# Attention and top-k routing on one core: groups of two batches, scores over all 128 rows, and another order of the engines' work

## The chip, the core and the metric

The kernel runs on one core of a Trainium2 chip. The metric is device time in microseconds (us) from start to end of one execution. Times below are those of this one core.

## The reference, cut to what matters

All arrays are float32. `x` is 64 batches of 750 time steps by 32 features; each batch becomes 92 tokens of 128 values. Then comes one attention layer with 8 heads of 16, and one product-key layer that picks 16 of 256 pairs per token and head.

```python
def reference(x, ...):
    h = tok_ref(x, tok_W, tok_b)                        # (64, 92, 128)
    h = h + attn_ref(_layernorm(h), Wq, bq, Wk, bk, Wv, bv, Wo, bo)
    h = h + ffn_ref(_layernorm(h), W_q, keys, down_embed, up_embed)
    return h

def tok_ref(x, W, b):                                   # patches of 16 steps, stride 8
    patches = x[:, idx, :].reshape(batch, 92, 512)
    return einsum('bpf,df->bpd', patches, W) + b

def attn_ref(x, ...):                                   # 8 heads of 16
    scores = einsum('bhqd,bhkd->bhqk', Q, K) * 0.25
    ctx = einsum('bhqk,bhkd->bhqd', softmax(scores), V)
    return merge(ctx) @ Wo + bo

def ffn_ref(x, ...):                                    # 8 heads, 64 keys on each of 2 sides
    sim = einsum('pbnhd,hkpd->pbnhk', q, keys)
    sx, ix = top_k(sim[0], 16)
    sy, iy = top_k(sim[1], 16)
    scores, pk_idx = top_k((sx[..., :, None] + sy[..., None, :]).reshape(b, n, 8, 256), 16)
    h = gelu(einsum('bnd,bnhkd->bnhk', x, down_embed[pk_idx]))
    return einsum('bnhk,bnhkd->bnd', softmax(scores) * h, up_embed[pk_idx])
```

`pk_idx` indexes positions of the 256 sums, so only 50 fixed rows of the two tables (those that can be among the best 16 of two sorted lists) are ever used. Both kernels rely on that.

## The kernel before

**Work.** Attention is done per *unit*: four (batch, head) pairs of 92 queries by 92 keys; there are 128 units. A unit is a row of steps on several engines. TensorE computes `scores`; VectorE (`row_max`) takes the negated row maximum from PSUM; ScalarE (`exps`) makes four exponentials; TensorE transposes them (`probs_T`); ScalarE copies (`copy_pT`); TensorE multiplies by the values (`values`, with a column of ones that gives the row sum). Four units fill a `ctx_raw` buffer (ScalarE `copy_ctx`), VectorE inverts the row sums (`invert_sums`) and GpSimd scales (`normalise`).

**Groups.** `SIZES = [2] * 3 + [4] * 14 + [2]` batches per group, 18 groups; a group of four batches has eight units. For each group a *front* (`front_tok`, `front_center`, layernorm on GpSimd, `front_xnT`, `front_q`, `front_k`, `front_v`) makes q, k, v, and a *tail* (`tail_ctxT`, `tail_h2`, `tail_center`, layernorm on GpSimd, `tail_xn2T`, `down`) makes the input of the second layer. The tokens are also cut into 46 *tiles* of 128. Per tile TensorE makes two halves of similarities (`sim`); VectorE does a first top-k (`first_topk`, six blocks of eight instructions) and, once GpSimd has formed the 50 sums per head (`sums`), a second one (`second_topk`, eight blocks of four). So there are 46 x 14 = 644 blocks. The *late* part of a tile is then softmax and weights on GpSimd (`denominators`, `select`, `weights`, `weigh`, ending in `u`), and `late_uT` and `late_out` on TensorE, in sets of three tiles.

**Scores.** Four strips of 32 rows of q and k hold two heads each. k is kept twice, once with the even heads' rows zeroed and once with the odd ones', so a matmul over 32 rows gives two heads at once; a unit is one strip of two batches:

```python
r = 32 * strip
for i in range(2):
    b = 2 * pair + i
    last = mm(S[j % 2][0:NP, 2 * i * NP:2 * (i + 1) * NP], qT[g % 2][r:r + 32, b * NP:(b + 1) * NP],
              kT[g % 2][r:r + 32, b], start=True, stop=True)
```

**Order.** Every engine has one instruction queue, written out by hand, and runs it in order; semaphores tie the queues together. TensorE's loop (L504 and on) issues the scores two units ahead (`scores(g, n + 2)`, which waits for the exponentials of the unit two before it), then `probs_T(j)` and `values(j - 1)`, and then the front, tail and late steps that eight positions of a group assign to this unit. VectorE spreads the 14 blocks of each tile of set g over the units of group g + 2, with the row maxima between them:

```python
TOPK_IN = {g + 2: SETS[g] for g in range(GROUPS)}
```

Where a position has no similarity half, `keep_warm` issues a matmul of 512 columns whose result nobody reads. SyncE (SP) issues the loads of x and the stores of the output.

Of the kernel before, what the change touches and what calls it, by code (L numbers as in the profile page):

```python
# [6 lines left out]
ALU = mybir.AluOpType  # L7
# [6 lines left out]
DM = 128  # L14
# [8 lines left out]
SIZES = [2] * 3 + [4] * 14 + [2]  # L23
GROUPS = len(SIZES)
B0 = [sum(SIZES[:g]) for g in range(GROUPS + 1)]
UNITS = [2 * n for n in SIZES]
U0 = [2 * b for b in B0]
MAXB = max(SIZES)

TOKENS = BATCH * NP  # L30
NT = TOKENS // 128
SETS = [list(range(B0[g] * NP // 128, B0[g + 1] * NP // 128)) for g in range(GROUPS)]
TS = max(len(s) for s in SETS)
SET_OF = {t: s for s, tiles in enumerate(SETS) for t in tiles}
RING, GRING = 2, 4
XRING = 4
SLOT = {t: TS * (s % RING) + t - SETS[s][0] for t, s in SET_OF.items()}
PREV = {t: max([u for u in range(t) if SLOT[u] == SLOT[t]], default=-1) for t in range(NT)}


TOPK_IN = {g + 2: SETS[g] for g in range(GROUPS)}
LAST_STEP = GROUPS + 1
DVE_FRONT, DVE_TAIL = 3, 1


LATE = [list(s) for s in SETS[:-1]] + [[t] for t in SETS[-1]]
LATE_OF = {t: k for k, tiles in enumerate(LATE) for t in tiles}
LATE_IN = {g: [g - 3] for g in range(3, LAST_STEP)}
LATE_IN[LAST_STEP] = list(range(GROUPS - 2, len(LATE)))
LATE_BEFORE = [sum(len(LATE_IN.get(h, [])) for h in range(g)) for g in range(LAST_STEP + 2)]  # L50


def sims_in(g, pos):

    at = {6: (g - 1, 0, 0), 7: (g - 1, 0, 1), 1: (g - 2, 1, 0), 2: (g - 2, 1, 1), 3: (g - 2, 2, 0), 4: (g - 2, 2, 1)}
    if pos in at:
        s, i, k = at[pos]
        if 0 <= s < GROUPS and i < len(SETS[s]):
            return SETS[s][i], k


def sims_until(g, pos):

    return sum(1 for h in range(g + 1) for p in range(8) if sims_in(h, p) and (h, p) < (g, pos))


def parts_of(g):

    parts = []
    for t in TOPK_IN.get(g, []):  # L70
        parts += [("first", t, i) for i in range(6)]
        if t:
            parts += [("second", t - 1, i) for i in range(8)]
    return parts


def slot_after(part, later):

    for g in range(LAST_STEP):
        parts = parts_of(g)  # L80
        if part in parts:
            count = UNITS[g] if g < GROUPS else 8
            n = (parts.index(part) + 1) * count // max(len(parts), 24) + later
            while g < LAST_STEP and n >= (UNITS[g] if g < GROUPS else 8):
                g, n = g + 1, n - (UNITS[g] if g < GROUPS else 8)
            return g, n


CAND_EXP_AT = {t: slot_after(("first", t, 5), 3) for t in range(SETS[-1][0])}
TOP_EXP_AT = {k: slot_after(("second", tiles[-1], 5), 1) for k, tiles in enumerate(LATE)}  # L90
# [34 lines left out]
C_END = C_COL + 7  # L125
COL_B, COL_BQ, COL_BK, COL_BV, COL_BO, COL_ME, COL_MO = range(7)
# [8 lines left out]
def build(nc, x, wpack, qkpack, up, out):  # L135
    out_rows = out.rearrange("b p d -> (b p) d")

    with ExitStack() as ctx:
# [14 lines left out]
        cols = sb("cols", [128, 7])  # L153
        w_sim = sb("w_sim", [128, NSIM])
        w_down = sb("w_down", [128, NC])
        w_up = sb("w_up", [NC, DM])
        bk_even = sb("bk_even", [128, 1])
        bk_odd = sb("bk_odd", [128, 1])
# [3 lines left out]
        xT = [sb(f"xT{i}", [128, MAXB, 2, NSEG]) for i in range(XRING)]  # L162
        hT = sb("hT", [128, TOKENS])
        h2T = sb("h2T", [128, TOKENS])

        hc = sb("hc", [NP, MAXB, DM])
        ss = sb("ss", [NP, MAXB])
        var = sb("var", [NP, MAXB])
        rstd = sb("rstd", [NP, MAXB])
        junk = sb("junk", [128, 2, MAXB, DM])  # L170
        power = sb("power", [128, MAXB])
        xn = sb("xn", [NP, MAXB, DM])
        xnT = sb("xnT", [128, MAXB * NP])
        qT = [sb(f"qT{i}", [128, MAXB * NP]) for i in range(2)]
        kT = [sb(f"kT{i}", [128, MAXB, 2, NP]) for i in range(2)]
        vx = [sb(f"vx{i}", [NP, MAXB, HEADS, PV]) for i in range(2)]
# [5 lines left out]
        ctx_tok = sb("ctx_tok", [NP, MAXB, DM])  # L182
        ctxT = sb("ctxT", [128, MAXB * NP])
        hc2 = sb("hc2", [128, TS, DM])
        ss2 = sb("ss2", [128, TS])
        var2 = sb("var2", [128, TS])
        rstd2 = sb("rstd2", [128, TS])
        xn2 = sb("xn2", [128, TS, DM])

        NS = TS * RING  # L190
        xn2T = sb("xn2T", [128, NS, 128])
# [27 lines left out]
        u = sb("u", [128, NS, NC])  # L219
        uT = sb("uT", [NC, TS, 128])  # L220
# [4 lines left out]
        FB = [F0, F1]  # L225

# [7 lines left out]
        bk_ready = sem("bk_ready")  # L234
# [9 lines left out]
        q_ready, k_ready, v_ready = sem("q_ready"), sem("k_ready"), sem("v_ready")  # L244
# [25 lines left out]
        def cols_of(g):  # L270
            return slice(B0[g] * NP, B0[g + 1] * NP)
# [4 lines left out]
        def slots(tiles):  # L276
            return slice(SLOT[tiles[0]], SLOT[tiles[-1]] + 1)

        def gslots(tiles):
            at = TS * (SET_OF[tiles[0]] % GRING) - SETS[SET_OF[tiles[0]]][0]  # L280
            return slice(at + tiles[0], at + tiles[-1] + 1)

        def slot_of(pos, count):

            return pos * count // 8
# [903 lines left out]
```

## Time and profile before

| | |
|---|---|
| median of 3 runs | 820.01 us (809.92 to 828.73) |
| the profiled execution | 808.69 us, of which its span (first to last instruction) is 806.7 us |
| mean granted TensorE clock | 0.80 of 2.4 GHz |
| busy | TensorE 666.6 us, VectorE 608.6 us, ScalarE 438.8 us, GpSimd 406.5 us |
| the chain that ended last | TensorE 39%, VectorE 29%, GpSimd 19%, waits of unnamed cause 10%, ScalarE 3% |

Busy is the union of an engine's instructions. Two instructions of one engine overlap in time (one is still being written when the next starts), so the price of one in a row of its kind is the distance from start to start, not its own duration. In the rows, PE is TensorE, PEld its weight loads, DVE VectorE, ACT ScalarE, POOL GpSimd. A float32 matmul is shown as two instructions, so "x4" in a row of the timeline is two matmuls.

### The profile page before, as it was taken

Reading aid. Unit: us, or ns where it says so; the run is one execution under the profiler, and the core shown is the slowest. Engines: PE = TensorE matmul, PEld = TensorE weight load, DVE = VectorE, ACT = ScalarE, POOL = GpSimd, SP = SyncE. Lnnn points to the kernel's source line nnn. Section 1 sums busy time; section 2 is a strip of 40 time slices with the busy share of each in tenths; the row PEclk is TensorE's granted clock in tenths of the full one; section 3 lists DMA queues with packets and bytes.
Section 4 is the critical chain, followed back from the end, with each engine's and each line's share of the span. In section 5 each row is a group of like instructions: output and inputs, shape, how many; then the busy total and the mean of one; then the engine's idle time right before and its main releaser. Section 6 shows DMA issues by size and latency. Waiting matters only on the chain.

```text
span 806.7 us, 16459 instructions
## 1 busy us (share of the span) xinstructions
PE 666.6 (83%) x3486; PEld 452.2 (56%) x3486; DVE 608.6 (75%) x5360; ACT 438.8 (54%) x1329; POOL 406.5 (50%) x940
## 2 busy tenths in 40 slices
PE   7897798999989888979999989999898894584404
PEld 5664555666666655756676757666665662352202
DVE  2124141748998966997999999999985799779973
ACT  2334645636847564856585858585845582342301
POOL 1012133352747373737584849494837382466472
PEclk9797977858979797987797989797969795656555
DMA  5000000000000100000000000000000000000000
GB/s 140 20 20 19 1 21 1 23 1 23 2 26 2 30 2 12 20 26 2 11 21 18 14 21 2 11 2 11 2 11 2 11 2 8 0 10 2 11 1 16
DMA packets 9887, 11.65 MB, mean 14 GB/s; under 512 B 970, under 2 KB 7676, under 8 KB 9724
## 3 DMA queue, kind: packets, MB, share of 16 engines
q1 hardware_dynamic: 9644, 10.35, 4.7%
q14 instruction: 71, 0.58, 0.2%
q8 instruction: 28, 0.46, 0.2%
q10 hardware_dynamic: 144, 0.26, 0.1%
HBM read 7.59 MB, written 3.01 MB: 13 GB/s over the span
## 4 chain that ended last, share of the span: by engine, by line
PE 39%; DVE 29%; POOL 19%; issue 10%; ACT 3%; POOLq 0%; DVEq 0%; ACTq 0%
DVE sims L813 9%; DVE best L816 6%; PE ps L377 6%; PE ps L333 6%; POOL cand L1051 5%; DVE best L811 5%; PE ps L398 4%; POOL wnorm L1094 3%; PE ps L464 3%; PE ps L465 3%; PE ps L446 3%; PE ps L385 3%; PE ps L441 3%; POOL wsum L1101 2%; DVE left L838 2%
## 5 line engine op out<-in xcount | busy, mean ns | idle before, releaser
L845 DVE TENSOR_REDUCE negm<-ps 92x4 f32<-92x368 f32 x128 | 66.7, 523 | 137.0 <-PE ps L377 136.1
L813 DVE MATCH_REPLACE8 sims<-best,sims 128x64 f32<-128x64 f32 x736 | 143.7, 207 | 0.0
L619 ACT ACTIVATE probs<-ps,negm 92x92 f32<-92x92 f32 x512 | 128.8, 336 | 21.8 <-DVE negm L845 21.5
L1051 POOL TENSOR_TENSOR cand<-less 128x32 f32<-128x32 f32 (+5 forms) x506 | 124.1, 284 | 9.2 <-POOL less L1038 8.0
L377 PE MATMUL ps<-kT,qT 32*92 32x184 f32 x512 | 108.8, 362 | 12.6 <-ACT probs L619 11.4
L377 PEld LDWEIGHTS ps<-kT,qT 32*92 32x92 f32 x512 | 68.7, 169 | 73.6 <-issue 54.8
L441 PE MATMUL ps<-w_sim,xn2T 128*128 128x512 f32 x184 | 109.8, 686 | 0.0
L398 PE MATMUL ps<-vx,probsT 92*92 92x17 f32 x1024 | 108.4, 240 | 0.0
L398 PEld LDWEIGHTS ps<-vx,probsT 92*92 92x92 f32 x1024 | 106.7, 180 | 0.1
L811 DVE MAX8 best<-sims 128x8 f32<-128x64 f32 x736 | 98.3, 208 | 3.7 <-ACT sims L671 3.7
L1061 POOL TENSOR_TENSOR ctx_tok<-ctx_raw,rl 92x256 f32<-92x256 f32 x31 | 19.2, 619 | 157.0 <-DVE rl L852 157.0
L816 DVE MAX8 best<-sims 128x8 f32<-128x64 f32 x736 | 98.1, 209 | 0.0
L1038 POOL TENSOR_TENSOR less<-best 128x256 f32<-128x256 f32 x46 | 28.2, 613 | 96.5 <-DVE best L816 96.1
L385 PE MATMUL ps<-ident,probs 92*92 92x92 f32 x512 | 72.4, 269 | 3.4 <-ACT probsT L626 3.4
L671 ACT ACTIVATE sims<-ps 128x512 f32<-128x512 f32 x92 | 55.0, 598 | 33.4 <-PE ps L441 32.7
L385 PEld LDWEIGHTS ps<-ident,probs 92*92 92x92 f32 x512 | 47.8, 134 | 44.3 <-issue 39.1
L333 PE MATMUL ps<-xT,w_tok 128*128 128x368 f32 (+1 forms) x144 | 69.3, 649 | 0.0
L626 ACT ACTIVATE probsT<-ps 92x368 f32<-92x368 f32 x128 | 62.0, 484 | 11.1 <-PE ps L385 10.8
L838 DVE MATCH_REPLACE8 left<-top,left 128x49 f32<-128x49 f32 x368 | 66.4, 193 | 0.0
L833 DVE MATCH_REPLACE8 left<-top,cand 128x42 f32<-128x42 f32 x368 | 63.6, 185 | 0.0
L457 PE MATMUL ps<-ident,u 128*50 128x128 f32 x46 | 10.3, 329 | 61.8 <-POOL u L1110 61.2
L813 DVE MATCH_VALUE_LOAD sims<-best,sims 128x8 f32 x736 | 57.9, 79 | 0.0
(118 smaller groups left out, 1203.7 us busy)
## 6 DMA issues: line engine op xcount, KB each, us to landing
xT<-x_dram SPq DMA_DIRECT2D x14, 372.0 KB, 3.1
out_dram<-out_sb SPq DMA_DIRECT2D x12, 192.0 KB, 2.0
sims<-qkpack_dram SPq DMA_DIRECT2D x1, 768.0 KB
xT<-x_dram SPq DMA_DIRECT2D x4, 186.0 KB, 4.4
out_dram<-out_sb SPq DMA_DIRECT2D x3, 128.0 KB, 1.8
w_tok<-wpack_dram ACTq DMA_DIRECT2D x1, 256.0 KB, 3.5
w_att<-wpack_dram SPq DMA_DIRECT2D x1, 256.0 KB, 4.4
out_dram<-out_sb SPq DMA_DIRECT2D x4, 64.0 KB, 1.5
```

The costliest lines, as they stand in the source:

```text
L333: last = mm(W0[:, 0:SIZES[g] * NP], w_tok[:, c, :], xT[g % XRING][:, 0:SIZES[g], c % 2, c // 2:c // 2 + NP], start=(c == 0), stop=(c == NC ...
L377: last = mm(S[j % 2][0:NP, 2 * i * NP:2 * (i + 1) * NP], qT[g % 2][r:r + 32, b * NP:(b + 1) * NP], kT[g % 2][r:r + 32, b], start=True, sto ...
L385: last = tr(PT[0:NP, i * NP:(i + 1) * NP], probs[j % 2][:, i, :], ident[0:NP, 0:NP])
L398: last = mm(CT[0:NP, at:at + PV], probsT[j % 2][:, i, :], vx[g % 2][:, 2 * pair + b, h, :], start=True, stop=True)
L441: mm(FB[k][:], xn2T[:, SLOT[t], :], w_sim[:, k * HALF:(k + 1) * HALF], start=True, stop=True).then_inc(sim_ps, 1)
L619: last = run(probs[j % 2][:, i, :], S[j % 2][0:NP, i * NP:(i + 1) * NP], ACT.Exp, bias=negm[:, j % 8, i:i + 1])
L811: last = dve.max(best[:, at, p, h, 0:8], src)
L813: last = dve.match_replace(out=src, in_to_replace=best[:, at, p, h, 0:8], in_values=src, imm_value=TAKEN)
L816: last = dve.max(best[:, at, p, h, 8:16], src)
L838: last = dve.match_replace(out=left[:, at, h, 1:], in_to_replace=top[:, at, h, 8:16], in_values=left[:, at, h, 1:], imm_value=TAKEN)
L845: dve.tensor_reduce(negm[:, j % 8, :], S[j % 2][0:NP, 0:4 * NP].rearrange("p (j k) -> p j k", j=4), AX_X, ALU.max, negate=True).then_inc(m ...
L1051: last = tt(dst, sx, sy, ALU.add)
```

## The change

1. All groups have two batches (32 groups of four units). Each front and tail step has half the columns and is issued about twice as often. The late steps still go in sets of three tiles, by a table of their own (`LATE_AT`).
2. Scores are one matmul per unit over all 128 rows: k is laid out per head (`kT[128, batch, head, key]`, zero outside the 16 rows of its head), so one batch and four heads come from 368 columns. For the first four groups VectorE writes all of this layout (eight instructions a group). From group 4 on ScalarE copies k once into `k_all`, and SP issues eight DMAs a group that place the heads' rows (`place_k`), the zeros staying from before.
3. One table of positions replaces the per-group one: iteration j of every engine's loop belongs to unit j and has positions 2j and 2j + 1. With the constants below `START` works out to 16: TensorE issues `probs_T` and `values` in the second half of an iteration up to unit 15, and directly behind the scores from unit 16 on.
4. VectorE's first 636 blocks go at one rate of 636 / 128 = 4.97 a unit from iteration 16 on (up to 20 of them earlier, as their data come), and end in iteration 143, 16 after the last unit. The last tile's second top-k, eight blocks, follows.
5. The `keep_warm` matmuls are gone from the loop. `u` and `w_up` are padded to 128.

```diff
-SIZES = [2] * 3 + [4] * 14 + [2]
-TOPK_IN = {g + 2: SETS[g] for g in range(GROUPS)}
+NB = 2
+GROUPS = BATCH // NB
+UNITS = 2 * NB
...
+TOK, CENTER, XNT, K, Q, V = 0, 1, 3, 4, 5, 6
+CTXT, H2, CENTER2, XN2T = 13, 14, 15, 18
+SIM_AT = ((19, 20), (22, 23))
...
+RATE = len(BLOCKS) / LAST_UNIT
+FIRST_AT = [0] + [14 * t - 8 for t in range(1, NT)]
+SIMS_DONE = [(SIM_POS[t, 1] + 5) // 2 for t in range(NT)]
+START = min(j for j in range(9, 20) if all(j + FIRST_AT[t] // RATE >= SIMS_DONE[t] for t in range(NT)))
+EAGER = 20
+def blocks_until(j):
+    ready = max([14 * t + 6 for t in range(NT) if SIMS_DONE[t] <= j], default=0)
+    steady = max(0, min(len(BLOCKS), int(RATE * (j - START + 1))))
...
+            def place_k(g):
+                n = NB
+                sp.wait_ge(k_copied, g + 1)
+                wait(sp, s_ps, UNITS * (g - 1))
+                for h in range(HEADS):
+                    rows = slice(DK * h, DK * h + DK)
+                    sp.dma_start(kT[g % 2][rows, 0:n, h, :], k_all[rows, 0:n, :]).then_inc(k_placed[g % 2][h // 4], 16)
...
             def scores(g, n):
-                r = 32 * strip
-                for i in range(2):
-                    b = 2 * pair + i
-                    last = mm(S[j % 2][0:NP, 2 * i * NP:2 * (i + 1) * NP], qT[g % 2][r:r + 32, b * NP:(b + 1) * NP],
-                              kT[g % 2][r:r + 32, b], start=True, stop=True)
-                last.then_inc(s_ps, 1)
+                        pe.wait_ge(k_placed[g % 2][half], 64 * ((g - DVE_FRONT) // 2 + 1))
                 wait(pe, exp_ready, j - 1)
+                mm(S[j % 2][0:NP, 0:4 * NP], qT[g % 2][:, b * NP:(b + 1) * NP], kT[g % 2][:, b, 4 * half:4 * half + 4, :],
+                   start=True, stop=True).then_inc(s_ps, 1)
...
+            for j in range(LAST_POS // 2 + 1):
+                if j + 2 < LAST_UNIT:
+                    scores((j + 2) // UNITS, (j + 2) % UNITS)
+                for pos in (2 * j, 2 * j + 1):
+                    if pos % 2 == (j < START):
+                        if j < LAST_UNIT:
+                            probs_T(j)
+                        if 0 < j <= LAST_UNIT:
+                            values((j - 1) // UNITS, (j - 1) % UNITS)
...
-                        if front and not half and (pos % 2 if g < 2 else pos):
-                            if g == 0 and n >= 2:
-                                pe.wait_ge(wsim_ready, 2)
-                            wait(pe, sim_ready, sims_until(g, pos))
-                            keep_warm(F1, 512)
```

**TensorE, about three units in the middle of the kernel.** The first piece is from before (`ps<-kT,qT` scores, `ps<-ident,probs` transposes, `ps<-vx,probsT` values, `ps<-w_sim,xn2T` a half of the similarities, `ps<-ident,xn` transposes behind a layernorm, `ps<-xnT,w_att` q or k, `ps<-warm` the matmul that nobody reads).

```order
L441 MATMUL ps<-w_sim,xn2T 128x512
L352 MATMUL ps<-xnT,w_att 128x368
L377 MATMUL ps<-kT,qT 92x184 x2
L385 MATMUL ps<-ident,probs 92x92 x4
L398 MATMUL ps<-vx,probsT 92x17 x4
L424 MATMUL ps<-ident,xn 128x128 x3
L357 MATMUL ps<-xnT,w_att 128x368
L446 MATMUL ps<-warm 128x512
L385 MATMUL ps<-ident,probs 92x92 x4
L398 MATMUL ps<-vx,probsT 92x17 x4
L432 MATMUL ps<-w_down,xn2T 128x50 x3
```

The same engine and part of the kernel in the changed one, two units:

```order
L451 MATMUL ps<-kT,qT 92x368
L458 MATMUL ps<-ident,probs 92x92 x4
L471 MATMUL ps<-vx,probsT 92x17 x4
L503 MATMUL ps<-ctxT,w_att 128x184
L504 MATMUL ps<-hT,ident 128x184
L414 MATMUL ps<-ident,xn 128x92 x2
L509 MATMUL ps<-center,h2T 128x128 x2
L419 MATMUL ps<-xnT,w_att 128x184
L451 MATMUL ps<-kT,qT 92x368
L458 MATMUL ps<-ident,probs 92x92 x4
L471 MATMUL ps<-vx,probsT 92x17 x4
```

Scores are one matmul of 368 columns instead of two of 184, the group's own steps have 184 columns and two parts instead of 368 and four, and more of them fall between two units' scores.

**VectorE, in the middle of the kernel.** Before (`negm<-ps` is a row maximum, `rl<-ctx_raw` is `invert_sums`, the rest are blocks of the two top-k):

```order
L811 MAX best<-sims 128x8 x16
L813 MATCH_REPLACE sims<-best,sims 128x64 x16
L816 MAX best<-sims 128x8 x8
L852 RECIPROCAL rl0<-ctx_raw0 92x16
L845 TENSOR_REDUCE negm<-ps3 92x4
L816 MAX best<-sims 128x8 x8
L831 MAX top<-cand8 128x8 x8
L833 MATCH_REPLACE left<-top,cand 128x42 x8
L845 TENSOR_REDUCE negm<-ps2 92x4
```

And in the changed kernel:

```order
L869 TENSOR_REDUCE negm<-ps 92x4
L876 RECIPROCAL rl<-ctx_raw 92x16
L862 MATCH_REPLACE left<-top,left 128x49 x8
L835 MAX best<-sims 128x8 x16
L837 MATCH_REPLACE sims<-best,sims 128x64 x8
L869 TENSOR_REDUCE negm<-ps 92x4
L837 MATCH_REPLACE sims<-best,sims 128x64 x8
L840 MAX best<-sims 128x8 x16
L855 MAX top<-cand 128x8 x8
L869 TENSOR_REDUCE negm<-ps 92x4
```

`invert_sums` moves from just ahead of a row maximum, with a unit's blocks before it, to directly behind one, with that unit's blocks after it.

**SP, from group 4 on.** In the changed kernel the queue that held loads and stores alone now has eight small DMAs per group:

```order
L362 DMA kT<-k_all 16x2x92 x8
L348 DMA xT<-x_dram 128x372
L362 DMA kT<-k_all 16x2x92 x8
L354 DMA out_dram<-out_sb 128x3x128
L348 DMA xT<-x_dram 128x372
```

A group's placing stands behind the load, and in some groups the store, of the position before it.

## Rows read from the trace of the kernel before

**Rows 1.** The profile page: busy time per engine, and the clock in 40 slices.

```profile
PE 666.6 (83%) x3486; PEld 452.2 (56%) x3486; DVE 608.6 (75%) x5360; ACT 438.8 (54%) x1329; POOL 406.5 (50%) x940
PEclk9797977858979797987797989797969795656555
```

**Rows 2.** Busy time by stage: window, length, engines (instructions), granted clock, DMA share, GB/s.

```profile
0.00:93.00 93.00, 77.47 (x390) 53.91 (x390) 21.65 (x100) 34.83 (x116) 13.97 (x37) 0.85 0.17 43
93.00:387.00 294.00, 266.38 (x1413) 180.35 (x1413) 215.55 (x1882) 180.12 (x557) 143.49 (x337) 0.83 0.05 13
387.00:580.00 193.00, 182.96 (x1057) 127.05 (x1056) 192.14 (x1732) 134.49 (x409) 128.44 (x291) 0.88 0.04 12
580.00:687.00 107.00, 86.31 (x471) 59.72 (x469) 87.31 (x778) 59.62 (x178) 55.26 (x128) 0.79 0.02 6
687.00:806.00 119.00, 53.52 (x162) 31.13 (x160) 91.94 (x871) 29.76 (x72) 65.30 (x150) 0.59 0.02 7
```

**Rows 3.** The source line of the row maximum: durations, first and last start.

```profile
L845 DVE TENSOR_REDUCE negm<-ps x128: 466/536/541, 14.8 to 687.4; 92x4 f32<-92x368 f32 x128
```

**Rows 4.** Timeline of VectorE: start, duration, instruction.

```profile
485.39 0.54 DVE L845 TENSOR_REDUCE negm<-ps 92x4 f32<-92x368 f32 x1
485.84 0.98 DVE L836 MAX8 top<-left 128x8 f32<-128x49 f32 x8
```

**Rows 5.** Timeline of VectorE near the end.

```profile
787.30 0.74 DVE L831 MAX8 top<-cand 128x8 f32<-128x20 f32 x8 [6.06 <-POOL left L1051]
```

**Rows 6.** Timeline of TensorE in a stretch at full clock.

```profile
495.34 0.86 PE L377 MATMUL ps<-kT,qT 32*92 32x184 f32 x4
496.13 0.52 PE L385 MATMUL ps<-ident,probs 92*92 92x92 f32 x4
...
497.45 0.78 PE L357 MATMUL ps<-xnT,w_att 128*128 128x368 f32 x2
498.07 1.02 PE L446 MATMUL ps<-warm 128*128 128x512 f32 x2
498.93 0.48 PE L385 MATMUL ps<-ident,probs 92*92 92x92 f32 x4
...
507.58 0.87 PE L377 MATMUL ps<-kT,qT 32*92 32x184 f32 x8
```

**Rows 7.** Timeline of TensorE in the first groups of two batches.

```profile
45.69 1.50 PE L333 MATMUL ps<-xT,w_tok 128*128 128x184 f32 x8
...
50.91 0.57 PE L412 MATMUL ps<-ctxT,w_att 128*128 128x184 f32 x2
51.32 0.47 PE L413 MATMUL ps<-hT,ident 128*128 128x184 f32 x2
...
68.50 4.26 PE L333 MATMUL ps<-xT,w_tok 128*128 128x368 f32 x8
```

**Rows 8.** Timeline of TensorE around a fall of the clock.

```profile
430.07 0.84 PE L457 MATMUL ps<-ident,u 128*50 128x128 f32 x3 [1.81 <-POOL u L1110]
430.83 1.54 PE L377 MATMUL ps<-kT,qT 32*92 32x184 f32 x8
```

**Rows 9.** Groups of instructions on GpSimd: total, mean ns, idle before.

```profile
L1021 POOL TENSOR_TENSOR rstd<-var,power 92x4 f32<-92x4 f32 x14 | 14.5, 1033 | 1.2
L1021 POOL TENSOR_TENSOR rstd<-var,power 92x2 f32<-92x2 f32 x4 | 2.8, 709 | 0.3
```

**Rows 10.** SP's queue at the start, and DMA issues with time to landing.

```profile
1.16 0.42 SPq L307 DMA_DIRECT2D cols<-wpack_dram  x1
1.63 0.42 SPq L308 DMA_DIRECT2D center<-wpack_dram  x1
...
xT<-x_dram SPq DMA_DIRECT2D x4, 186.0 KB, 4.4
```

More of the change, by code:

```diff
@@ L20 @@
 EPS = 1e-5
-SIZES = [2] * 3 + [4] * 14 + [2]
[L24 to L28, printed above, removed]
+NB = 2
+GROUPS = BATCH // NB
+UNITS = 2 * NB
+LAST_UNIT = UNITS * GROUPS
 TOKENS = BATCH * NP
 NT = TOKENS // 128
[L32 to L35, printed above, removed]
@@ L50 @@
[L50 to L74, printed above, removed]
@@ L77, in slot_after @@
[L77 to L90, printed above, removed]
+GCOLS = NB * NP
@@ new lines, with front_at, sooner, tail_at @@
+SIM_AT = ((19, 20), (22, 23))
+EARLY_TAILS = 2
+def front_at(pos, part):
+    for f in range(1, GROUPS):
+        at = K if f < EARLY_FRONTS and part in (Q, V) else part
+        if pos == 8 * f - (12 if f == 1 else 13) + at:
+            return f
+def sooner(g):
+    return 2 if g < EARLY_TAILS else 0
+def tail_at(pos, part):
+    for g in range(GROUPS):
+        if pos == 8 * g + part - sooner(g):
+            return g
+SIMS = {8 * g + at - sooner(g): (t, k) for g in range(GROUPS) for i, t in enumerate(SETS[g]) for k, at in enumerate(SIM_AT[i])}
@@ new lines, with slot_after @@
+END = min(j for j in range(300) if blocks_until(j) == len(BLOCKS)) + 1
+def slot_after(what, t, i):
+    if t == NT - 1 and what == "second":
+        return END
+    i = BLOCKS.index((what, t, i))
+    return min(j for j in range(END) if blocks_until(j) > i)
+CAND_EXP_AT = {2 * slot_after("first", t, 5) + (8 if t < NT - 2 else 3): t for t in range(NT)}
+TOP_EXP_AT = {2 * slot_after("second", tiles[-1], 5) + 5: k for k, tiles in enumerate(LATE[:-1])}
+INVERT_DEN_AT = {slot_after("second", tiles[-1], 5) + 3: k for k, tiles in enumerate(LATE[:-2])}
@@ new lines, with late_positions, take @@
+WEIGHTS_AT = {2 * slot_after("second", tiles[-1], 5) + 12: k for k, tiles in enumerate(LATE[:-2])}
+def late_positions():
+    used, at = set(), {}
+    def take(pos):
+        while pos in used or not (pos % 8 in (0, 3) or pos > 8 * GROUPS + 20):
+            pos += 1
+        used.add(pos)
+        return pos
+    wish = []
+    for k, tiles in enumerate(LATE):
+        wish.append((8 * SET_OF[tiles[-1]] + 19, 0, "down", k))
+        if k < len(LATE) - 2:
+            wish.append((2 * slot_after("second", tiles[-1], 5) + 15, 1, "uT", k))
+    for at_least, _, what, k in sorted(wish):
+        at[take(at_least)] = (what, k)
+        if what == "uT":
+            at[take(at_least + 1)] = ("out", k)
+    return at
@@ L93, in late_end @@
+LATE_AT = late_positions()
+SUMS_AT = {2 * slot_after("first", t, 5) + 5: t for t in range(NT)}
+DEN_AT = {2 * slot_after("second", tiles[-1], 5) + 7: k for k, tiles in enumerate(LATE[:-2])}
+LAST_POS = max(max(LATE_AT) + 2, 2 * END + 2)
 def late_end(t):
@@ L388, in values @@
             def values(g, n):
-                pair, strip, j = n // 4, n % 4, U0[g] + n
+                b, half, j = n // 2, n % 2, UNITS * g + n
                 pe.wait_ge(pT_ready, j + 1)
@@ L792, in _ @@
+            exp_top(len(LATE) - 1)
+            for k in (len(LATE) - 2, len(LATE) - 1):
                 late_uT(k)
```

754 lines of the change are left out of this document (343 added, 411 removed).

## The prediction

> **What bounds the kernel now.** I read the table of stages first [rows 2]. The reader is to see one engine after another at its limit. From 387 to 580 us VectorE is busy 192.14 of 193 us: it alone sets the pace. That stage is five groups of eight units with 15 tiles, 38.6 us a group, 4.83 us a unit. TensorE is nearly as full there, 182.96 us. From 93 to 387 us, seven groups or 56 units, VectorE is idle 78 us of 294 and TensorE is busy 266 of 294 at a mean clock of 0.83; the pace is 294 / 56 = 5.25 us a unit. From 687 to 806 us no unit is left (the last row maximum starts at 687.4 [rows 3]) and for 119 us VectorE works off the top-k that lags behind, busy 91.94 us.
>
> So the total is VectorE's work plus its idle time: 608.6 us busy [rows 1] and 198 us idle, of which 71 lie before 93 us, 78 until 387, 1 until 580, 20 until 687 and 27 after. The profiled execution took 808.7 us, 2 more than its span, 11 less than the median of three and 1 less than the fastest of them. I sum against the profiled one, put nothing on top for the median, and leave those 11 us to the range.
>
> **VectorE in the changed kernel.** No top-k instruction goes or comes. Its price: in 387 to 580 us, 40 row maxima at 0.45 us from start to start (485.39 to 485.84 [rows 4]) are 18 us, 15 reciprocals some 2.6 us (an estimate at under 0.2 each), and the other 171.5 us are 15 x 14 blocks, 0.817 us each. The new rate of 4.97 blocks costs 4.06 us a unit; with a row maximum (0.45) and the reciprocals (0.06) VectorE needs **4.57 us a unit**. The old 4.83 was no dearer work: it was three tiles in eight units, where now the tiles are spread evenly and the lag is 16 units. The early part gets 32 instructions that lay out k, once, in a stage where VectorE is idle 71 us; that idle time hides them. If it didn't, they would cost at most one row maximum's price each, 14 us.
>
> **TensorE in the changed kernel.** Before, it was busy 182.96 / 5 = 36.6 us per eight units [rows 2]. Per eight units the change takes away one `keep_warm`, 498.07 to 498.93, 0.86 us [rows 6]. Scores: two strip matmuls take 495.34 to 496.13, 0.79 us; one of 368 columns is like 497.45 to 498.07, 0.62 us [rows 6], at most 0.70. But once per group the old scores of two units, on two different strips, stood next to each other and together took 0.87 us, no longer than one unit's 0.86 [rows 6]; that overlap is lost. So 7 x 0.79 = 5.5 becomes 8 x 0.66 = 5.3, a gain of 0.2. Halved groups: a token step of 184 columns takes up to 1.50 us [rows 7], twice that is 3.0, against 8 x 0.31 = 2.5 for 368 columns; four single matmuls (q, k, and the two of h2) go from 0.62 to twice 0.41 (50.91 to 51.32 [rows 7]), 0.8 more. Sum: 36.6 - 0.9 - 0.2 + 0.5 + 0.8 = **36.8 us per eight units, 4.60 a unit**, at the same share of slow clock. That is as much as VectorE's 4.57: the two are level, and whatever TensorE waits for comes on top.
>
> The small-K row of the Trainium skill (TensorE: Matmul & The Clock Gate, "Why this matters for your kernels") speaks against the new scores: matmuls of few rows on distinct row groups run concurrently, and one alone costs what a full one does. The pair at 507.58 agrees with the first half. By that page alone the columns would cost the same before and after and only the overlap would be lost, 0.8 us per eight units, so about 11 us over the kernel where my rows give a gain of 3.
>
> **TensorE's waits.** In 387 to 580 us it is idle 10 us, 2.0 per eight units. Each group has its round trips through ScalarE and GpSimd (layernorm of the front, of the tail, `ctx_tok`), and there are now two groups per eight units. GpSimd's part of one hardly shrinks: the power in the layernorm takes 709 ns for two batches against 1033 for four [rows 9]. So I take twice the idle time, 4 us per eight units: 40.8 / 8 = 5.1 us a unit. Against it stands that scores run two units ahead, `invert_sums` now stands ahead of a unit's blocks instead of behind them, and the transposes and values directly behind the scores reach `copy_ctx` sooner; the wait for `ctx_tok` should shrink. Bounds: below, VectorE's 4.57; above, the 5.25 of the stage from 93 to 387 us with the 0.25 a unit that doubled waits add, 5.5. I take **5.0**, nearer to the sum.
>
> **The clock.** A wait of 1.81 us for `u` at 430.07 was followed by scores at 1.54 us where the same pair took 0.87 at full clock [rows 6, 8]. So a wait costs about 1.8 times every later step for as long as the low clock (1.2 GHz) lasts. Most `keep_warm` matmuls stood in the early groups; their loss could lower the clock there. I price it inside the 5.0 and the bound 5.5.
>
> **The new DMAs.** k goes through SP: eight issues a group at 0.47 us from start to start (1.16 to 1.63 [rows 10]), and a landing of up to 4.4 us, the longest in the table [rows 10]. The first four, which the group's first unit needs, have landed 1.9 + 4.4 = 6.3 us after k is copied, all eight after 8.2. k is copied about midway in the unit after its matmul, some 1.5 units or 7.5 us before the first scores need it, the second half of the heads one unit later. So they are hidden, with 1 us to spare in the worst case. What they displace on SP, loads of x four groups ahead and stores, nobody waits for soon.
>
> **The sum.** Early part: the first row maximum starts at 14.8 us [rows 3]. A two-batch group from token step to token step took 68.50 - 45.69 = 22.8 us [rows 7], 5.7 a unit, with three `keep_warm` (2.6 us) in it that are gone: 5.05. VectorE's steady rate starts in earnest at iteration 20, as the first 20 blocks are done by then: 15 + 20 x 5.05 = 116 us. Iterations 20 to 127: 108 x 5.0 = 540. Iterations 128 to 143 have only blocks: 16 x 4.06 = 65. The last tile: before, from its second top-k (787.30 [rows 5]) to the end of the span 19.4 us; I take 19. Sum 740 us, and 2 around the span: **742 us**.
>
> Where the 66 us come from: the lag after the last unit, 119 us, becomes 84; the middle's uneven rate and starved stage give the other half.
>
> **Rivals.**
> (a) *TensorE and its round trips set the pace throughout.* The low clock and GpSimd's longer queue keep VectorE waiting as in 93 to 387 us. At 5.5 us a unit: 116 + 594 + 65 + 21 = 796 us; at 5.25, 769. For it: TensorE has no slack, 4.60 against 4.57. Against it: the late stage before ran at VectorE's limit with nearly the same load.
> (b) *VectorE's limit.* Waits hide entirely in the lead of two units: 107 + 108 x 4.57 + 65 + 19 = 685, plus 2 = 687 us (early units at 4.6). For it: before, VectorE was full for 193 us with TensorE's idle time in the shadow.
> (c) *k arrives late; slower than before.* If a small scattered write takes much longer than the landings shown, or SP stands at a store's wait when k is ready, the first scores of each of the 28 groups from 4 on wait, and everything behind them on TensorE with them. It decides once four placements land more than some 7.5 us after the copy; each further microsecond costs 28 us. At 11 us it is 3.5 x 28 = 98, so 840 us.
> (d) *No difference.* Attention gains nothing over 5.25 a unit, the early units take 5.7 and clocks fall without `keep_warm`: 129 + 594 + 65 + 21 = 809 us.
>
> **How the numbers follow.** Forecast 0.55, (a) 0.18, (b) 0.12, (c) 0.07, (d) 0.08. The range for 8 in 10 leaves out (c), most of (d) and the bottom of (b): 692 to 803 us. Two per cent, about what a measurement of this kernel can tell from no change, is 804 to 836 us. The forecast, (b) and (a) lie below it but for a corner of (a): faster 0.84; within 0.10; slower 0.06.
>
> **What the profile afterwards would show.** Row maxima 5.0 us apart in the mean from unit 22 on (4.6 for (b), 5.5 for (a)); unit 22's at about 116 us; the last one some 85 us before the end, against 119. VectorE busy 610 to 620 us with about 125 idle. TensorE busy near 600 us, scores of one unit 0.62 to 0.70 us at full clock, and its longest waits on GpSimd's `xn` and `ctx_tok`. The first scores of a group waiting on a DMA would be (c). The sum is wrong above all if the granted clock falls well below 0.8: TensorE has no room for it.

## The result, and the profile after

| | median us | lowest to highest | ratio to before, 95% interval |
|---|---|---|---|
| before | 820.09 | 809.92 to 828.73 | |
| changed | 772.27 | 768.02 to 788.49 | 0.944 [0.931, 0.957] |

The change took 48 us off, where 78 were forecast; 772 lies inside the range of 692 to 803 us. The medians are of all executions and the ratios of the means of those within 1.5% of a kernel's fastest, to which the profiled execution of the changed kernel does not belong: it is its slowest, 788.49 us, at a mean granted clock of 0.80 where its fastest had 0.83, so its times per unit are, as an estimate, 2 to 3% above those of the median.

The page answers to [rows 1]. VectorE's work is as forecast (620.7 us, against 610 to 620), TensorE's 16 us more than the 600 given there:

```profile
PE 616.0 (78%) x3382; PEld 459.6 (58%) x3382; DVE 620.7 (79%) x5390; ACT 436.6 (56%) x1437; POOL 422.8 (54%) x1003
...
PEclk9968978786958888999998995888989869576555
```

The table of stages, which answers to [rows 2] (same columns):

```profile
0.00:116.00 116.00, 98.53 (x555) 74.71 (x556) 50.71 (x265) 58.17 (x208) 26.36 (x69) 0.85 0.13 31
116.00:300.00 184.00, 154.78 (x824) 116.45 (x825) 152.90 (x1362) 107.97 (x360) 99.29 (x236) 0.79 0.07 17
300.00:500.00 200.00, 165.99 (x993) 125.12 (x992) 174.06 (x1550) 129.37 (x428) 127.50 (x300) 0.88 0.07 19
500.00:690.00 190.00, 159.25 (x879) 118.59 (x879) 161.83 (x1438) 113.52 (x379) 109.43 (x257) 0.81 0.06 15
690.00:786.00 96.00, 37.44 (x138) 24.77 (x137) 81.22 (x782) 27.61 (x64) 60.19 (x142) 0.59 0.03 10
```

Until 690 us no stage is at any engine's limit any more. The stage in which VectorE was full for 193 us is gone: from 116 to 690 us it is busy 488.8 of 574 us and TensorE 480.0. Both wait, and the table of waits says for whom. First the source line of the row maximum (it answers to [rows 3]):

```profile
L869 DVE TENSOR_REDUCE negm<-ps x128: 473/527/539, 16.1 to 685.8; 92x4 f32<-92x368 f32 x128
```

The page's group of the scores, with the idle time before them at the end:

```profile
L451 PE MATMUL ps<-kT,qT 128*92 128x368 f32 x256 | 124.0, 571 | 85.8 <-ACT probs L688 85.3
```

TensorE's waits from 116 to 686 us (us in total, times, longest):

```profile
PE ps L451 <- ACT probs L688: 76.1, 57, 2.9
PE ps L436 <- ACT qT L668: 8.3, 21, 0.5
...
PE ps L498 <- POOL ctx_tok L1052: 3.3, 3, 1.6
PE ps L414 <- POOL xn L1016: 1.6, 1, 1.6
```

TensorE is idle 94 us between 116 and 686, and 76.1 of them are one wait: the scores of a unit for the exponentials of two units before, because the two share a bank. The two waits that the prediction named, `xn` and `ctx_tok`, are 4.9 us together.

One such wait, in the timeline of the changed kernel (start, duration, engine, line, from the scores of one unit to those of the next):

```profile
426.66 0.53 DVE L869 TENSOR_REDUCE negm<-ps 92x4 f32<-92x368 f32 x1
...
428.03 0.78 PE L451 MATMUL ps<-kT,qT 128*92 128x368 f32 x2
...
429.57 0.65 PE L407 MATMUL ps<-center,hT 128*92 128x128 f32 x4
...
430.06 1.02 PE L532 MATMUL ps<-w_sim,xn2T 128*128 128x512 f32 x2
430.26 0.38 ACT L654 ACTIVATE hc<-ps 92x256 f32<-92x256 f32 x1 [1.11 <-PE ps L407]
...
430.54 0.26 ACT L656 ACTIVATE junk<-ps 92x128 f32<-92x128 f32 x1
...
430.92 0.32 PE L498 MATMUL ps<-ident,ctx_tok 92*128 92x92 f32 x2
...
431.12 0.60 ACT L740 ACTIVATE sims<-ps 128x512 f32<-128x512 f32 x1
...
431.61 1.00 ACT L688 ACTIVATE probs<-ps,negm 92x92 f32<-92x92 f32 x4
...
432.76 0.83 PE L451 MATMUL ps<-kT,qT 128*92 128x368 f32 x2 [1.51 <-ACT probs L688]
```

ScalarE stands 1.11 us at the centred `hc`, then copies it, squares it twice and copies `sims`, results of TensorE's first half of the iteration, and only then computes the exponentials, whose row maximum had been there since 427.2. TensorE's second half is one transposition pair of 0.3 us (L498), so it is done at 431.2 and stands 1.51 us.

### The profile page after: what moved, and what is told of

The parts are those of the page before. It is cut to its first block, busy times and chain, and to the rows that moved or that the text cites. A ratio compares the mean times of both kernels' runs of the same rounds, so it can differ in the third digit from the quotient of the medians.

```text
span 786.4 us, 16890 instructions
## 1 busy us (share of the span) xinstructions
PE 616.0 (78%) x3382; PEld 459.6 (58%) x3382; DVE 620.7 (79%) x5390; ACT 436.6 (56%) x1437; POOL 422.8 (54%) x1003
## 4 chain that ended last, share of the span: by engine, by line
PE 57%; ACT 16%; DVE 13%; issue 7%; POOL 7%; ACTq 0%; POOLq 0%; DVEq 0%
PE ps L451 12%; PE ps L471 10%; PE ps L532 7%; ACT probs L688 7%; PE ps L458 5%; PE ps L400 5%; DVE sims L837 4%; DVE best L840 3%; POOL cand L1044 2%; DVE best L835 2%; PE ps L503 2%; PE ps L509 2%; PE ps L504 2%; ACT junk L656 2%; PE ps L429 2%
## 5 line engine op out<-in xcount | busy, mean ns | idle before, releaser
L451 PE MATMUL ps<-kT,qT 128*92 128x368 f32 x256 | 124.0, 571 | 85.8 <-ACT probs L688 85.3
L1012 POOL TENSOR_SCALAR var<-ss 128x1 f32<-128x1 f32 (+2 forms) x64 | 12.2, 191 | 244.0 <-ACT junk L717 124.9
L869 DVE TENSOR_REDUCE negm<-ps 92x4 f32<-92x368 f32 x128 | 67.5, 527 | 80.3 <-PE ps L451 80.3
L532 PE MATMUL ps<-w_sim,xn2T 128*128 128x512 f32 x184 | 114.7, 713 | 1.8 <-ACT xn2T L726 1.8
L471 PE MATMUL ps<-vx,probsT 92*92 92x17 f32 x1024 | 113.7, 246 | 0.0
L471 PEld LDWEIGHTS ps<-vx,probsT 92*92 92x92 f32 x1024 | 112.7, 189 | 0.8 <-ACT probsT L695 0.8
L451 PEld LDWEIGHTS ps<-kT,qT 128*92 128x92 f32 x256 | 37.1, 180 | 113.2 <-issue 68.2
L458 PEld LDWEIGHTS ps<-ident,probs 92*92 92x92 f32 x512 | 61.0, 142 | 51.1 <-issue 35.6
L710 ACT ACTIVATE h2T<-ps,bo_all 128x184 f32<-128x184 f32 x31 | 12.8, 414 | 84.7 <-PE ps L504 84.7
L400 PE MATMUL ps<-xT,w_tok 128*128 128x184 f32 x256 | 55.0, 366 | 0.0
```

Source lines behind the costliest of these rows:

```text
L400: last = mm(W0[:, 0:GCOLS], w_tok[:, c, :], xT[g % XRING][:, 0:NB, c % 2, c // 2:c // 2 + NP], start=(c == 0), stop=(c == NCH - 1))
L451: mm(S[j % 2][0:NP, 0:4 * NP], qT[g % 2][:, b * NP:(b + 1) * NP], kT[g % 2][:, b, 4 * half:4 * half + 4, :], start=True, stop=True).then_i ...
L458: last = tr(PT[0:NP, i * NP:(i + 1) * NP], probs[j % 2][:, i, :], ident[0:NP, 0:NP])
L471: last = mm(CT[0:NP, at:at + PV], probsT[j % 2][:, i, :], vx[g % 3][:, b, h, :], start=True, stop=True)
L532: mm(FB[k][:], xn2T[:, xslot(t), :], w_sim[:, k * HALF:(k + 1) * HALF], start=True, stop=True).then_inc(sim_ps, 1)
L869: dve.tensor_reduce(negm[:, j % 8, :], S[j % 2][0:NP, 0:4 * NP].rearrange("p (j k) -> p j k", j=4), AX_X, ALU.max, negate=True).then_inc(m ...
```

## Two theories

**Theory L (lockstep).** ScalarE handles at each place of its row what TensorE made one place before, and the exponentials of unit j+1 stand behind that. With two places a unit, TensorE's first half, ScalarE's copies of it, the exponentials and the next scores are a chain with only TensorE's second half beside it. Transposes and values, moved directly behind the scores, leave the second half and no longer cover it.

**Rival G (rival (a) of the prediction).** GpSimd's round trips and the low clock set the pace; the exponentials only come late because everything does. A further rival was that the reciprocals (`invert_sums`), now ahead of a unit's blocks, make VectorE wait and hold the row maxima back.

## Experiments

Ratios are to the kernel before, run on the same chip in the same job; its medians there were 816.3 (e1 to e4), 819.8 (e5 to e8) and 816.1 us (e9, e10).

| | median us | ratio, 95% interval | clock, profiled |
|---|---|---|---|
| e1_second_half | 732.1 | 0.896 [0.890, 0.903] | 0.81 |
| e2_exps_early | 703.8 | 0.859 [0.853, 0.866] | 0.87 |
| e3_invert_later | 769.2 | 0.939 [0.932, 0.946] | 0.84 |
| e4_both | 705.8 | 0.862 [0.856, 0.869] | 0.87 |
| e5_early_second_half | 714.9 | 0.874 [0.867, 0.880] | 0.84 |
| e6_before_no_warm | 831.6 | 1.015 [1.007, 1.023] | 0.72 |
| e7_k_in_32 | 1027.4 | 1.257 [1.250, 1.264] | 0.71 |
| e8_after_warm | 792.1 | 0.956 [0.946, 0.967] | 0.84 |
| e9_exps_whole_unit | 736.5 | 0.902 [0.894, 0.909] | 0.86 |
| e10_k_in_16 | 710.6 | 0.874 [0.868, 0.880] | 0.86 |

### e1: transposes and values in the second half

```diff
-                    if pos % 2 == (j < START):
+                    if pos % 2 == 1:
```

> Transposes and values stand in the second half of every iteration, also from unit 16 on; all else as in the changed kernel (772 us). Theory L (lockstep): TensorE's iteration starts with scores that wait for exponentials which ScalarE has queued behind its copies of what TensorE made in the first half of the iteration before; the 0.96 us of transposes and values then lie between those copies' sources and the next scores, so the idle time before scores (85 us) shrinks, to some 750 us in all, unless invert_sums, which waits for a unit's values, gives it back on VectorE (idle before the reciprocal 39 us, then 60 to 100). Theory G (GpSimd's round trips and the low clock set the pace): within 1% of 772 us.

732 us, 40 less than the changed kernel. So this part of the new order of the engines' work costs that much in it. The same place of a group as above, on TensorE in e1:

```profile
454.03 0.78 PE L451 MATMUL ps<-kT,qT 128*92 128x368 f32 x2
454.65 0.60 PE L407 MATMUL ps<-center,hT 128*92 128x128 f32 x4
455.09 1.02 PE L532 MATMUL ps<-w_sim,xn2T 128*128 128x512 f32 x2
455.95 0.48 PE L458 MATMUL ps<-ident,probs 92*92 92x92 f32 x4
456.26 0.75 PE L471 MATMUL ps<-vx,probsT 92*92 92x17 f32 x8
456.87 0.36 PE L498 MATMUL ps<-ident,ctx_tok 92*128 92x92 f32 x2
458.20 0.83 PE L451 MATMUL ps<-kT,qT 128*92 128x368 f32 x2 [0.97 <-ACT probs L688]
```

The transposes and values (0.92 us from 455.95 to 456.87) now stand between the results that ScalarE copies and the next scores. This unit takes 4.17 us where it took 4.73. Nor did values directly behind the scores bring `copy_ctx` sooner, as the prediction hoped: VectorE's idle time before `rl` was 39 us in the changed kernel and is 20 here.

Theory L also expected the idle time before the scores to shrink, and that came only in small part: 85.3 us became 76.5. From the row maximum of unit 22 to that of unit 127 the profiled execution of e1 (754.09 us) needed 5.11 us a unit where that of the changed kernel needed 5.46; 0.12 of the difference is TensorE's idle time (0.90 to 0.79) and 0.23 its busy time (4.55 to 4.32), at a granted clock of 0.86 against 0.83 in that stretch. So e1 shows what the place costs; that it costs this by longer waits alone is not shown, as most of the gain is busy time, and with it the clock.

### e2: the exponentials ahead of the copies

```diff
-                if j < LAST_UNIT:
-                    exps(j)
+                if j == 0:
+                    exps(0)
...
                 for pos in (2 * j, 2 * j + 1):
+                    if pos % 2 and j + 1 < LAST_UNIT:
+                        exps(j + 1)
```

> ScalarE makes a unit's exponentials half an iteration earlier, ahead of its copies of what TensorE made in the first half; nothing else is moved. L: TensorE's idle time before scores falls from 85 us to under 30, the pace from about 5.4 to some 4.9 us a unit, 720 to 735 us in all. G: the wait moves to ctx_tok, xn and the like, and the time stays within 1.5% of 772 us.

704 us, 68 below the changed kernel, from moving ScalarE's exponentials half a unit; no work was taken away. The same place once more, both engines in e2:

```profile
408.31 0.78 PE L451 MATMUL ps<-kT,qT 128*92 128x368 f32 x2
...
408.89 1.00 ACT L688 ACTIVATE probs<-ps,negm 92x92 f32<-92x92 f32 x4
...
408.93 0.48 PE L458 MATMUL ps<-ident,probs 92*92 92x92 f32 x4
...
410.54 0.38 ACT L654 ACTIVATE hc<-ps 92x256 f32<-92x256 f32 x1 [0.65 <-PE ps L407]
...
411.20 0.32 PE L498 MATMUL ps<-ident,ctx_tok 92*128 92x92 f32 x2
...
411.36 0.78 PE L451 MATMUL ps<-kT,qT 128*92 128x368 f32 x2
...
411.40 0.60 ACT L740 ACTIVATE sims<-ps 128x512 f32<-128x512 f32 x1
```

The exponentials are done at 409.9, before `hc`; the next scores follow 3.05 us after the last ones, at once behind L498. Its long stage:

```profile
111.00:593.00 482.00, 410.95 (x2575) 307.49 (x2574) 461.58 (x4142) 341.21 (x1121) 326.39 (x762) 0.90 0.08 20
```

And the scores' wait from 111 to 593 us:

```profile
PE ps L451 <- ACT probs L688: 16.9, 13, 2.2
```

VectorE is busy 96% of the long stage: it is the limit again, as in rival (b). Row maxima are 4.80 us apart (units 22 to 127), of which its own work is 4.6, the prediction's 4.57. GpSimd's work and its round trips are the same as in the changed kernel, so G's claim on GpSimd is refuted. The clock rose with the waits gone: 0.90 in the long stage, with not one matmul more. It is a large part of what the edit is worth: against e3 below, whose unit takes 5.31 us, the 4.80 here are 0.27 us less of TensorE's idle time (0.97 to 0.70) and 0.24 less of its busy time (4.34 to 4.10) for the same matmuls.

### e3 and e4: the reciprocals one unit later, alone and with e2

```diff
-                if j % UNITS == 0 and 0 <= g < GROUPS:
+                if j % UNITS == (0 if g < DVE_TAIL else 1) and 0 <= g < GROUPS:
```

> VectorE inverts the row sums one unit later (iteration 4g + 5 instead of 4g + 4). VectorE's idle time before the reciprocal, 39 us, goes. If VectorE sets the pace even in part, 740 to 755 us; if TensorE and ScalarE hold each other (L), most of it turns up again as VectorE's idle time before row maxima, and the time is 762 to 772 us.

> The edits of the two runs before together. L: with the lockstep loosened VectorE sets the pace, near 4.6 to 4.7 us a unit, and the reciprocal's wait then counts: 700 to 715 us, more gain than the sum of both alone. G: within 2% of 772 us.

769 us alone and 706 with e2: no difference to 772 and 704, so e4 did not bring the more than summed gain that was expected of it. The wait before `rl` is real and goes (39.4 us to 0.3), but nothing hangs on its place. In e3 10 of the 39 us turn up before the row maximum (90.7 us idle before it, 80.3 in the changed kernel) and 8 before `rden`; the rest is about the 19 us by which its profiled execution, 769.35 us, is shorter than that of the changed kernel.

### e5: e2 with transposes and values in the second half

The edit of e1 on top of e2.

> The changed kernel with the exponentials ahead of ScalarE's copies (as in e2_exps_early) and, besides, transposes and values in the second half of every iteration. If the harm of their place directly behind the scores lay only in the lockstep of scores, exponentials and copies (theory L), that lockstep is already gone in e2_exps_early, VectorE is the limit at 4.6 us a unit either way, and the time stays within 2% of that run's 704 us: 692 to 718, with VectorE again busy 88% of the span. If the place is worse for a reason of its own (its work stands ahead of the group's round trips, so these start later), another 15 us or more go: below 690 us. If the place is better once exponentials are early, as they can then be transposed at once: 720 us or more, with longer waits of VectorE's rl on ctx_raw.

715 us, inside the 692 to 718 that theory L expected. With the exponentials early, the second half is no longer the better place: its ratio, 0.874 [0.867, 0.880], lies above that of e2, 0.859 [0.853, 0.866]. So directly behind the scores costs 40 us in the changed kernel and none in e2, where it may be worth some 12 us; e2 and e5 ran on different chips, and their intervals just miss each other. The place is not bad in itself.

### e6 and e8: the matmuls that only keep TensorE warm

e6 is the kernel before without them, and without the waits in front of them, in its loop:

```diff
-                        if front and not half and (pos % 2 if g < 2 else pos):
...
-                            keep_warm(F1, 512)
```

> The kernel before without the matmuls that only keep TensorE warm inside the loop, which the change took away too; nothing else changes. They are 88 with the start's, busy 53 us, 21.5 us of it (30 of them) between 93 and 387 us, where TensorE is full and VectorE idle 78 us. If the clock of the rest doesn't depend on them, TensorE gets most of the 21.5 us back there and some at the start: 785 to 800 us against some 816, and the granted clock stays near that of before. If the clock falls without them, the stretch keeps its length or grows: 810 to 840 us with a lower granted clock. The prediction priced this inside its 5.0 us a unit.

e8 is the changed kernel with one of them in each group from group 4 on, behind a wait that held TensorE nowhere:

```diff
+                    if pos % 8 == 2 and 34 <= pos < 2 * LAST_UNIT:
+                        pe.wait_ge(sim_ready, sum(1 for p in SIMS if p < pos))
+                        keep_warm(F1, 512)
```

> The changed kernel with one matmul of 512 columns a group put back, on zeros, only to keep TensorE busy, in the first half of the group's second unit (28 of them, groups 4 to 31). Each takes some 0.22 to 0.43 us of TensorE. If the low clock is what makes the unit 5.46 us (the clock term of the prediction), the granted clock rises above the 0.80 of the changed kernel and the time falls by 10 us or more below its 769 to 772 us. If the lockstep makes it (theory L), TensorE only gets more to do between ScalarE's results and the next scores: 765 to 785 us, the scores' wait for the exponentials stays at some 75 us between 116 and 686 us, and the granted clock stays within 0.02.

e6 took 832 us, 1.5% more. Three of its stages; the second answers to the second row of [rows 2]:

```profile
0.00:93.00 93.00, 75.20 (x320) 58.09 (x321) 21.11 (x99) 30.73 (x105) 12.81 (x34) 0.64 0.16 43
93.00:387.00 294.00, 267.57 (x1397) 186.96 (x1398) 210.12 (x1835) 179.60 (x558) 139.47 (x327) 0.77 0.05 13
...
580.00:713.00 133.00, 120.44 (x529) 84.60 (x528) 97.96 (x869) 68.73 (x204) 64.54 (x149) 0.61 0.02 5
```

From 93 to 387 us 15 matmuls (30 instructions, 21.5 us) are gone, TensorE is as busy as before (267.6 against 266.4 us), and it gets through as much: 1397 instructions against 1383 without the warm ones, and 55 row maxima in either kernel, with VectorE 5 us less busy. There the fall of the granted clock, 0.83 to 0.77, only eats what was saved. The time is lost at the two ends. In the first 93 us the clock is 0.64 against 0.85, and the row maximum of unit 16 comes 15.4 us later; and over the last units it is 0.61 (580 to 713 us) against 0.79, and the last row maximum comes 25.6 us later than in the kernel before. (The two profiled executions are 26 us apart, the medians 12.) So this part of the change, for itself, costs some 1.5% in the kernel before. The changed kernel has no such start: its first 116 us had a clock of 0.85.

In e8 the clock rose (0.82 to 0.86 over its executions, against 0.80 to 0.83), by more than the 0.02 that theory L allowed, and the time did not fall: 777.5 to 796.6 us, a ratio of 0.956 whose interval overlaps that of the changed kernel. Two rows of e8 from 116 to 686 us say why:

```profile
PE ps L451 <- ACT probs L691: 75.0, 60, 2.9
...
L537 PE MATMUL ps<-warm 128*128 128x512 f32 x54 | 32.1, 680 | 0.0
```

The scores' wait stayed as it was, with the clock at 0.87 in place of 0.83. TensorE's busy time stayed too, 477.0 against 476.0 us, though some 27 of it are now the added matmuls (from start to start 0.86 us each, and 1.71 in the five that met the low clock, where 0.22 to 0.43 was expected; their 32.1 us of busy time overlap with their neighbours). So the other work took some 26 us less, and the matmuls that raised the clock used that up. The wait does not come from the clock, while the clock has a price of its own in the unit, which e8 does not take away.

### e7 and e10: k in smaller transfers, on e2

Each head's transfer is cut by batch and by rows (32 a group, e7), or by batch alone (16, e10):

```diff
-                    sp.dma_start(kT[g % 2][rows, 0:n, h, :], k_all[rows, 0:n, :]).then_inc(k_placed[g % 2][h // 4], 16)
+                    for b in range(n):
+                        for r in (DK * h, DK * h + DK // 2):
+                            rows = slice(r, r + DK // 2)
+                            sp.dma_start(kT[g % 2][rows, b, h, :], k_all[rows, b, :]).then_inc(k_placed[g % 2][h // 4], 16)
```

> e2_exps_early (704 us) with k laid out by 32 small transfers a group where there are 8: each is for one head, one batch and half of the rows, so the same bytes. It prices the rival that k arrives late. In e2_exps_early, k of one group was copied by 400.5 us, the eight transfers lay between 400.53 and 405.97, and the group's first scores began at 408.31. With issues 0.47 us apart and a landing of 1.8 us, the first sixteen are there 8.9 us after the copy, 1.1 us late, and all 32 after 16.4 us, some 5.5 us after the second scores of the group would have begun. If each lateness reaches the end, 28 groups make 28 x 5.5 = 154 us: up to 858 us. If the two units by which scores lead take half of it, some 780 us. If the transfers are issued faster than 0.47 us, or the slack is larger than that one place shows, 700 to 720 us, and the eight transfers of the change are far from mattering.

> e2_exps_early with 16 transfers for k a group, one for each head and batch. In e7_k_in_32 the 32 took 21.3 us from the first issue to the last landing and the group was 11.6 us longer than the 4 units' 18.7 us, which makes the point where it begins to cost some 21.3 - 11.6 = 9.7 us after the copy. 16 transfers at that run's 0.62 us take 16 x 0.62 + 1.8 = 11.7 us: 2 us late in each of 28 groups, 704 + 56 = 760 us if there is no slack in the scores' lead; if the lead of two units takes it, 704 to 715 us. Eight transfers (5.4 us) stay more than 4 us clear either way.

e7 took 1027 us, far above the 858 given as its worst case; e10 took 711, near e2's 704 (by the ratios, 0.874 against 0.859, some 12 us more). In the timeline of e7, three copies of k, the second scores of the group after the first of them, and SP's queue for one group:

```profile
490.99 0.43 ACT L677 ACTIVATE k_all<-ps,cols 128x184 f32<-128x184 f32 x1
...
513.89 1.53 PE L453 MATMUL ps<-kT,qT 128*92 128x368 f32 x2 [5.50 <-DMA kT<-k_all]
...
521.91 0.42 ACT L677 ACTIVATE k_all<-ps,cols 128x184 f32<-128x184 f32 x1
522.36 21.33 SPq L364 DMA_DIRECT2D kT<-k_all  x32
...
551.42 0.41 ACT L677 ACTIVATE k_all<-ps,cols 128x184 f32<-128x184 f32 x1
```

I had reckoned with one lateness per group. It is a loop: from the copy of k to the second scores, which need the last of the placements, it is 22.9 us, and 8.0 more to the next copy of k, which stands behind them in the row. That is 11.6 us a group more than e2 ((1027.4 - 703.8) / 28). In e10 one group's placements took 10.59 us from the start of the first issue to the end of the last, and so some 11.7 to the last landing:

```profile
406.84 10.59 SPq L363 DMA_DIRECT2D kT<-k_all  x16
```

and TensorE waited for them 10.8 us in all from 111 to 593:

```profile
PE ps L452 <- DMA kT<-k_all: 10.8, 8, 2.8
```

In the changed kernel a group's placements, and the time of one to its landing, are:

```profile
418.99 5.05 SPq L362 DMA_DIRECT2D kT<-k_all  x8
...
kT<-k_all SPq DMA_DIRECT2D x224, 11.5 KB, 1.8
```

Eight of them take some 6.3 us from the first issue to the last landing, about half of what e10 shows as nearly hidden. (The 5.4 us of the expectations end with the last issue, not with its landing.) Rival (c) had the right mechanism and was far from its point. The Trainium skill (DMA: Bandwidth & Descriptors, "Rules for kernel authors") says to coalesce many small transfers, as below 64 KB they are mostly overhead; e7 agrees, at the same bytes and 324 us more.

### e9: the exponentials a further half unit earlier

```diff
                 if 0 < j <= LAST_UNIT:
                     copy_pT(j - 1)
+                if j + 1 < LAST_UNIT:
+                    exps(j + 1)
```

> e2_exps_early with the next unit's exponentials a further half unit earlier: at the head of ScalarE's iteration, behind the copy of the transposed probabilities and ahead of every copy of a TensorE result. If half a unit of lead was all that the lockstep lacked and VectorE is the limit now (theory L), nothing more comes: 692 to 716 us, VectorE busy 86 to 89% of the span. If the scores' waits of 17 us that e2_exps_early still has between 111 and 593 us bind, they go, and with them up to 15 us: below 690 us. If the row maximum isn't ready that early, ScalarE stands at it with TensorE's results behind it: over 716 us, with a wait of the exponentials on negm far above the 20 to 45 us of the other versions.

736 us, 33 slower than e2: the third of the cases. From 111 to 593 us ScalarE now waits for the row maximum:

```profile
ACT probs L688 <- DVE negm L871: 63.9, 43, 6.1
```

and TensorE for ScalarE's copies behind it:

```profile
PE ps L407 <- ACT hT L649: 15.3, 7, 4.5
PE ps L458 <- ACT probsT L695: 14.0, 20, 2.4
```

In e2 the wait for the row maximum was 43.1 us, and TensorE had none for `hT` in this stretch. The scores' own wait for exponentials is gone (one of 2.1 us in the whole span), and it did not matter. On an engine that works in order, half a unit earlier was right and a whole one is too early.

## Why the prediction came out as it did

The sum in the prediction's own steps, against the profiled execution (788.5 us). Row maxima of units 22 to 127 stand in VectorE's iterations 20 to 125; between them lie 105 units. The row maxima are at 112.9 and 685.8 us, the last tile's second top-k starts at 769.05:

| term | forecast | measured |
|---|---|---|
| to iteration 20 | 116 | 112.9 |
| 105 units | 105 x 5.0 = 525 | 105 x 5.456 = 572.9 |
| iterations 125 to 143 | 3 x 5.0 + 65 = 80 | 83.3 |
| last tile | 19 | 17.4 |
| around the span | 2 | 2.1 |

All but one term hold within 4 us. **The step that failed is "TensorE's waits"**: 4 us per eight units were taken (twice the old idle time), and it was 94 us in 570, that is 0.90 a unit or 7.2 per eight. TensorE's work was forecast at 4.60 and was 4.56 a unit here; 4.56 + 0.90 = 5.46. e3, which differs from the changed kernel by the place of one VectorE instruction a group and was profiled at 769.35 us, gives 5.31 a unit: 4.34 of work at a clock of 0.87, and 0.97 of waits. So in an execution like the median the waits were taken 0.47 too small and the work 0.26 too large, at nearly the clock (0.88) of the stage that priced it. The two errors partly cancel, which is luck, and the 5.0 that I took below my own sum of 5.1 went the wrong way.

Two judgements made it small. I listed the round trips through GpSimd and ScalarE and doubled them, and wrote that scores run two units ahead. Those are the buffers; how late ScalarE comes to the exponentials is set by its own row, and that was not read. And I counted the move of transposes and values as a gain ("the wait for `ctx_tok` should shrink"), where e1 shows 40 us of cost. Nothing in the trace of before could have sized it at a glance: there eight places go to a group of eight units, and the idle time before the scores for the exponentials was 6.8 us between 93 and 387 us (groups of instructions of the kernel before, idle at the end):

```profile
L377 PE MATMUL ps<-kT,qT 32*92 32x184 f32 x223 | 49.5, 357 | 6.8 <-ACT probs L619 6.8
```

But the changed program's order of instructions on ScalarE, two places a unit with `exps` behind both, was there to be read.

What held: **VectorE's price.** 4.57 a unit was forecast, and its work in e2, where it is busy 96%, is 4.6. **Scores.** From 401.40 to 402.09 in the changed kernel is 0.69 us, within the 0.62 to 0.70 given:

```profile
401.40 0.86 PE L451 MATMUL ps<-kT,qT 128*92 128x368 f32 x2 [0.51 <-ACT probs L688]
402.09 0.48 PE L458 MATMUL ps<-ident,probs 92*92 92x92 f32 x4
```

In e2 it is 0.62 (408.31 to 408.93 above), against 0.79 for two strips of 184 columns [rows 6]: the gain came as my rows gave it. By the rule of the Trainium skill weighed there (TensorE: Matmul & The Clock Gate, "Why this matters for your kernels") the columns would have cost the same and only the overlap would be lost; the measurement decides against that reading here, as one matmul in place of two saved 0.1 us or more. **DMAs.** Hidden, as said, though the issues stood 0.64 us apart and not 0.47; a landing of 1.8 us in place of 4.4 made up for it. **The tail.** The terms held, but the sign to look for did not: "the last row maximum some 85 us before the end" forgot that it stands in iteration 125 of 143; by my own terms it was 80 + 19 = 99, and it is 100.6. **The clock.** It was priced inside the 5.0, and no stage before the tail had less than 0.79. Only e6 shows what leaving the warm matmuls away costs by itself, and in the kernel before; what it costs in the changed kernel is open.

Of the rivals, (a) gave the time best, 769 us at 5.25 a unit, but for a reason that did not hold: GpSimd's waits are 4.9 us. Its rate was right, and the wait that it named was not the one that mattered. (b) is what the kernel does once the lockstep is loosened: 704 us in e2, against 687.

How the 48 us split between the even rate of blocks, the halved groups and the scores of 128 rows was not tried; no run here undoes these alone. Nor was a third bank for the scores, which would take the shared buffer away.

## What to carry to other kernels

When work is cut into finer places, read the row of every in-order engine between a result and the buffer it frees: an instruction that could run at once, but stands behind copies of results that are not there yet, ties two engines together, and its wait shows up on a third. Put what frees a buffer ahead of what waits for the newest result, but not so far ahead that its own input is late; half a unit was worth 68 us here, the next half cost 33. The place of a step has no price of its own: the same move cost 40 us with that chain and nothing without it.

## What the runs showed of the hardware

With the same matmuls, TensorE's busy time went with the granted clock: 616.0 us in the changed kernel, 590.5 in e3 and 552.6 in e2, at mean clocks of 0.80, 0.84 and 0.87. Between e3 and e2 the clock rose as waits were taken away (0.97 to 0.70 us a unit), so that taking them away was worth more than their length. Between the changed kernel and e3 the waits are alike (0.90 and 0.97), and no run shows why these two executions got different clocks. A clock raised by matmuls on zeros (e8) brought no time: they took about as much time, 27 us, as it gave back.

Small transfers within SBUF landed in 1.8 us. Their distance in SP's queue hardly depended on their size. One issue of the changed kernel takes 0.59 us, so eight stand (5.05 - 0.59) / 7 = 0.64 us apart, and 32 of a quarter the size (0.62 us each, e7) stand (21.33 - 0.62) / 31 = 0.67 us apart.
